# Gated cross-attention with an expert layer: first-half exponentials kept in PSUM, four score banks and two job banks

### Which function is being tuned?

```python
def xattn(x, context, ...):
    xn = layer_norm(x, ln_g, ln_b)
    cn = layer_norm(context, cln_g, cln_b)
    q = (xn @ Wq).reshape(b, n, HEADS, DIM_HEAD).transpose(0, 2, 1, 3) * scale
    kv = cn @ Wkv
    k, v = kv[..., :DIM_HEAD], kv[..., DIM_HEAD:]
    attn = softmax(einsum('bhid,bjd->bhij', q, k), axis=-1)
    out = einsum('bhij,bjd->bhid', attn, v).transpose(0, 2, 1, 3).reshape(b, n, INNER) @ Wo
    ff = xn @ Wff1
    h, gate = ff[..., :FF_INNER], ff[..., FF_INNER:]
    return out + silu(gate) * h @ Wff2

def ffn(x, router_w, w1, w2):
    xf = x.reshape(-1, d)
    probs = softmax(xf @ router_w.T, axis=-1)
    topv, topi = top_k(probs, 2)
    topv = topv / (topv.sum(axis=-1, keepdims=True) + 1e-09)
    cw = (one_hot(topi, e) * topv[..., None]).sum(axis=1)
    h = gelu(einsum('td,edh->teh', xf, w1), approximate=False)
    return einsum('te,ted->td', cw, einsum('teh,ehd->ted', h, w2))

x = x + tanh(g_xattn[0]) * xattn(layernorm(x), ctx_1024, ...)
x = x + tanh(g_ffn[0]) * ffn(layernorm(x), ...)
```

### Which lines change?

The fp32 exponential of a step's first half is written over the scores it was computed from, in PSUM, and VectorE subtracts from there, now all 512 columns of the first half; GpSimd has the 512 columns of the second half, whose fp32 exponential still goes to `P32` in SBUF. Scores have four banks (two steps of two halves), side jobs have two. A first-half bank is free for new scores once VectorE's subtract of two steps before is done; a second-half bank once ScalarE's exponentials are. ScalarE no longer waits for the subtracts before its fp32 pass over the first half. The expert steps are changed in the same way.

```diff
-SRING = 3
-JRING = 3
-LOWD = 384
+SRING = 4
+JRING = 2
...
-        P32 = sb("P32", [P, 2, GC])
+        P32 = sb("P32", [P, 2, CH])
...
                         nc.scalar.activation(PH[0:kp, s % PRING, 0:CH], half_bank(s, 0)[0:kp, :], ACT.Exp,
                                              scale=SCALE).then_inc(exp_done, 1)
-                        if s >= 2:
-                            act.wait_ge(lo_dve, s - 1)
-                            act.wait_ge(lo_pool, s - 1)
-                        nc.scalar.activation(P32[0:kp, s % 2, 0:CH], half_bank(s, 0)[0:kp, :], ACT.Exp,
+                        nc.scalar.activation(half_bank(s, 0)[0:kp, :], half_bank(s, 0)[0:kp, :], ACT.Exp,
                                              scale=SCALE).then_inc(exp_done, 1)
...
-                    nc.gpsimd.tensor_tensor(PL[0:kp, s % PRING, LOWD:GC], P32[0:kp, s % 2, LOWD:GC],
-                                            PH[0:kp, s % PRING, LOWD:GC], ALU.subtract).then_inc(lo_pool, 1)
+                    nc.gpsimd.tensor_tensor(PL[0:kp, s % PRING, CH:GC], P32[0:kp, s % 2, :],
+                                            PH[0:kp, s % PRING, CH:GC], ALU.subtract).then_inc(lo_pool, 1)
...
-                    dve.tensor_tensor(PL[0:kp, s % PRING, 0:LOWD], P32[0:kp, s % 2, 0:LOWD],
-                                      PH[0:kp, s % PRING, 0:LOWD], ALU.subtract).then_inc(lo_dve, 1)
+                    dve.tensor_tensor(PL[0:kp, s % PRING, 0:CH], half_bank(s, 0)[0:kp, :],
+                                      PH[0:kp, s % PRING, 0:CH], ALU.subtract).then_inc(lo_dve, 1)
...
-                    if 2 * s + u >= SRING:
-                        pe.wait_ge(exp_done, 2 * (2 * s + u - SRING + 1))
+                    if s >= 2:
+                        if u == 0:
+                            pe.wait_ge(lo_dve, s - 1)
+                        else:
+                            pe.wait_ge(exp_done, EXPS * (s - 1))
...
-                        if half == 0 and k == LOWD // P:
+                        if half == 1 and k == 0:
 
                             pe.wait_ge(lo_pool, s + 1)
```

More of the change, by code:

```diff
@@ L232, in build @@
         acc = sb("acc", [P, B, N])
-        silu = P32[:, 0, :].rearrange("p (k n) -> p k n", n=CH)
+        silu = P32
         ffh = O_sb[:, :, :, :].rearrange("p a t c -> p a (t c)")
@@ L550, in exps @@
                             act.wait_ge(lo_pool, s - 1)
-                        nc.scalar.activation(P32[0:kp, s % 2, CH:GC], half_bank(s, 1)[0:kp, :], ACT.Exp,
+                        nc.scalar.activation(P32[0:kp, s % 2, :], half_bank(s, 1)[0:kp, :], ACT.Exp,
                                              scale=SCALE).then_inc(exp_done, 1)
@@ L559, in gelus @@
                         nc.scalar.activation(hid_hi[:, q % 2, 0, :], half_bank(NS + q, 0), ACT.Gelu).then_inc(gelu_done, 1)
[L560 to L565, removed]
+                        nc.scalar.activation(half_bank(NS + q, 0), half_bank(NS + q, 0), ACT.Gelu).then_inc(gelu_done, 1)
                     else:
@@ L572, in gelus @@
                             act.wait_ge(lo_pool, NS - 1 + q)
-                        nc.scalar.activation(P32[:, q % 2, CH:GC], half_bank(NS + q, 1), ACT.Gelu).then_inc(gelu_done, 1)
+                        nc.scalar.activation(P32[:, q % 2, :], half_bank(NS + q, 1), ACT.Gelu).then_inc(gelu_done, 1)
                 exps(0, 0)
@@ L665, in _ @@
                     pool.wait_ge(gelu_done, 4 * q + 4)
-                    nc.gpsimd.tensor_tensor(hid_lo[:, q % 2, 1, :], P32[:, q % 2, CH:GC], hid_hi[:, q % 2, 1, :],
+                    nc.gpsimd.tensor_tensor(hid_lo[:, q % 2, 1, :], P32[:, q % 2, :], hid_hi[:, q % 2, 1, :],
                                             ALU.subtract).then_inc(h_lo_pool, 1)
@@ L924, in low_probabilities @@
                     dve.wait_ge(exp_done, EXPS * s + 2)
-                    dve.tensor_tensor(PL[0:kp, s % PRING, 0:LOWD], P32[0:kp, s % 2, 0:LOWD],
-                                      PH[0:kp, s % PRING, 0:LOWD], ALU.subtract).then_inc(lo_dve, 1)
+                    dve.tensor_tensor(PL[0:kp, s % PRING, 0:CH], half_bank(s, 0)[0:kp, :],
+                                      PH[0:kp, s % PRING, 0:CH], ALU.subtract).then_inc(lo_dve, 1)
                 def low_hidden(q):
                     dve.wait_ge(gelu_done, 4 * q + 2)
-                    dve.tensor_tensor(hid_lo[:, q % 2, 0, :], P32[:, q % 2, 0:CH], hid_hi[:, q % 2, 0, :],
+                    dve.tensor_tensor(hid_lo[:, q % 2, 0, :], half_bank(NS + q, 0), hid_hi[:, q % 2, 0, :],
                                       ALU.subtract).then_inc(h_lo_dve, 1)
@@ L1241, in expert_in @@
                         pe.wait_ge(job_bank(here)[1], here // JRING + 1)
-                    if 2 * q + u >= SRING:
-                        pe.wait_ge(gelu_done, 2 * (2 * q + u - SRING + 1))
+                    if u == 0:
+                        pe.wait_ge(*((h_lo_dve, q - 1) if q >= 2 else (lo_dve, NS - 1 + q)))
                     else:
-                        pe.wait_ge(exp_done, 2 * (2 * (NS + q) + u - SRING + 1))
+                        pe.wait_ge(*((gelu_done, 4 * (q - 1)) if q >= 2 else (exp_done, EXPS * (NS + q - 1))))
                     cols = tokens_of(b)
```

### What does the profiler show before the change?

One profiled execution on the slowest core, in us unless ns is written; L12 is line 12 of the kernel. 1 busy time (PEld: TensorE's weight loads), 2 busy tenths in 40 slices (PEclk: granted clock), 3 DMA queues, 4 the chain that ended last, 5 costly groups with the idle time before them and its releaser, 6 DMA issues.

```text
span 422.8 us, 9650 instructions; the slowest of 8 cores (416.4 to 422.8 us)
## 1 busy us (share of the span) xinstructions
PE 353.8 (84%) x3786; PEld 280.0 (66%) x3786; DVE 334.6 (79%) x690; ACT 297.7 (70%) x574; POOL 204.1 (48%) x167
## 2 busy tenths in 40 slices
PE   0369898788988888999999899998787859979784
PEld 0336566566876666787888687786565638968783
DVE  3776879899879888986976987888968998574844
ACT  1465267577888798799887699898586757636771
POOL 8102255385768455555664555657343633223322
PEclk9997969899999999999999999999889898989998
DMA  7342029110010011001001000100000000000000
GB/s 188 95 84 83 2 55 308 39 26 2 2 27 2 2 39 30 2 2 26 2 2 27 2 2 6 22 2 2 3 2 0 2 3 2 0 2 0 2 14 12
DMA packets 6505, 11.86 MB, mean 28 GB/s; under 512 B 1338, under 2 KB 4156, under 8 KB 6460
## 3 DMA queue, kind: packets, MB, share of 16 engines
q1 hardware_dynamic: 5372, 7.05, 6.9%
q0 software_dynamic: 1056, 4.19, 3.5%
q10 hardware_dynamic: 32, 0.00, 0.0%
HBM read 8.00 MB, written 0.26 MB: 20 GB/s over the span
## 4 chain that ended last, share of the span: by engine, by line
PE 50%; DVE 25%; ACT 7%; issue 6%; DVEq 4%; POOL 4%; DMA 2%; POOLq 2%; SPq 1%; ACTq 0%
PE PS L1202 8%; PE PS L1118 7%; PE PS L1203 6%; DVE cm L883 6%; DVE PL L925 5%; PE PS L1226 4%; PE PS L1269 4%; PE PS L1230 3%; PE PS L1228 3%; PE PS L1252 3%; POOL PL L655 3%; PE PS L1067 2%; DMA wkv_sb<-Wkv_dram 2%; PE PS L1016 2%; ACT PH L547 2%
## 5 line engine op out<-in xcount | busy, mean ns | idle before, releaser
L655 POOL TENSOR_TENSOR PL<-P,PH 128x640 f16<-128x640 f32 (+1 forms) x104 | 150.5, 1448 | 121.9 <-ACT P L551 121.6
L883 DVE TENSOR_REDUCE cm<-PS 128x1 f32<-128x400 f32 x224 | 118.3, 565 | 12.6 <-PE PS L1118 11.1
L1226 PE MATMUL PS<-VH,PH 128*128 128x65 f16 (+1 forms) x832 | 91.1, 198 | 17.9 <-DVE PL L925 13.7
L1226 PEld LDWEIGHTS PS<-VH,PH 128*128 128x128 f16 (+1 forms) x832 | 76.0, 99 | 41.3 <-DVE PL L925 20.4
L1202 PE MATMUL PS<-QH,K 128*128 128x512 f32 (+1 forms) x208 | 98.5, 473 | 3.5 <-ACT P L551 3.4
L925 DVE TENSOR_TENSOR PL<-P,PH 128x384 f16<-128x384 f32 (+1 forms) x104 | 77.4, 745 | 20.0 <-ACT P L543 18.7
L1228 PE MATMUL PS<-VL,PH 128*128 128x64 f16 (+1 forms) x832 | 89.9, 195 | 0.0
L1230 PE MATMUL PS<-VH,PL 128*128 128x65 f16 (+1 forms) x832 | 89.6, 196 | 0.0
L1203 PE MATMUL PS<-QL,K 128*128 128x512 f32 (+1 forms) x208 | 84.7, 407 | 0.0
L547 ACT ACTIVATE PH<-PS 128x512 f16<-128x512 f32 (+1 forms) x104 | 63.1, 607 | 25.9 <-PE PS L1203 25.1
L1118 PE MATMUL PS<-K,QH 128*128 128x400 f32 x224 | 71.0, 372 | 10.8 <-DVE cm L883 9.1
(11 more groups left out here) (179 smaller groups left out, 562.1 us busy)
## 6 DMA issues: line engine op xcount, KB each, us to landing
w_raw<-w_dram POOLq DMA_DIRECT2D x2, 2048.0 KB, 16.3
QH<-QH SPq DMA_DIRECT2D x8, 256.0 KB, 2.9
K<-K SPq DMA_DIRECT2D x2, 416.0 KB, 3.8
ctx_sb<-ctx_dram SPq DMA_DIRECT2D x2, 384.0 KB, 3.9
ctx_sb<-ctx_dram SPq DMA_DIRECT2D x1, 768.0 KB, 5.7
wq_sb<-Wq_dram SPq DMA_DIRECT2D x1, 512.0 KB, 9.2
w_raw<-Wff_dram SPq DMA_DIRECT2D x1, 512.0 KB, 7.0
wo_sb<-Wo_dram SPq DMA_DIRECT2D x1, 512.0 KB, 9.9
```

What stands on the lines that cost most here:

```text
L655: nc.gpsimd.tensor_tensor(PL[0:kp, s % PRING, LOWD:GC], P32[0:kp, s % 2, LOWD:GC], PH[0:kp, s % PRING, LOWD:GC], ALU.subtract).then_inc(lo ...
L883: dve.tensor_reduce(cm[:, m // MC, m % MC:m % MC + 1], bank[:, 0:MCHUNKS[m % MC][1]], AX.X, ALU.max).then_inc(free, 1)
L1226: pe.matmul(O[:, half, o0:o0 + DH + 1], hi, VH[0:kp, b, kt, :], start=(kt == 0 and k == 0), stop=False, skip_group_check=True)
```

### How fast was the old version?

| | before |
|---|---|
| time, median of 3 runs | 423.88 us (423.79 to 435.63) |
| profiled execution, its time and span | 424.52 us, 422.8 us |
| TensorE (PE) busy | 353.8 us, 84% |
| VectorE (DVE) busy | 334.6 us, 79% |
| ScalarE (ACT) busy | 297.7 us, 70% |
| GpSimd (POOL) busy | 204.1 us, 48% |
| chain that ended last | PE 50%, DVE 25%, ACT 7%, issue 6% |

### What happened to the run time?

New time over old: 1.0273, so slower.

| | before | after |
|---|---|---|
| time, median | 424.11 us (10 runs) | 435.38 us (9 runs) |
| ratio to before | | 1.0273 (1.0251 to 1.0295) |
| span of the profiled execution | 422.8 us | 434.0 us |

What follows compares the result with a forecast made beforehand. In the attention steps TensorE and VectorE were taken as nearly full and holding each other up, so their coupling decides. 424 + 11 (lost job bank) - 3 (VectorE's subtract) - 4 (fourth score bank) = 428 us, range 413 to 441 us.

Steps and rivals of the forecast that it cites:

- the write-back: Attention steps: VectorE's 512-column subtract from PSUM takes 687 ns against 749; 6 us less over 96 steps, half credited, 3 us.
- the fourth score bank: Attention steps: scores' waits for ScalarE's exponentials, 6.0 us in 7 times, mostly go; a gain of 4 us.
- the price of the lost bank: Row maxima: with two job banks, 38 waits for a reduction each grow 565 ns, 21 us; 11 us stay as loss.
- Half of the 21 us: Row maxima: about half of the 21 us would only come forward from the wait for the following subtract; 11 us stay.
- GpSimd's share: Attention steps: GpSimd's subtract gets shorter; credited with nothing.
- The new wait of scores for the subtract: Scores wait for the subtract of two steps before, where the weighing would soon wait for it anyway; nothing added.
- The strongest way to the other side, 412 us: Attention steps: VectorE sets the pace, bank loss is nothing, both 6 us gains count fully; over 2% faster had chance 0.20.

### Why was the prediction wrong?

The forecast was 428 us, most likely within 2% of the kernel before; 435.4 us was measured. The direction and the kind of cause were right, and the time lies in the range of 413 to 441 us, but the loss came out near three times the forecast (11.3 us against 4).

- **The main cause is the job bank that went to the scores**, the third of the PSUM banks for TensorE's side jobs, above all the row maxima that VectorE reduces. With that bank taken away alone the kernel took 442.3 us against 424.1 us, 18.3 us more. With the write-back and its even split of columns alone, and three banks each, it took 416.6 us, 7.5 us less. With the banks moved (4 and 2) and no write-back it took 441.6 us, and the full change 435.4 us. Taken in this order the steps are +18.3 us for the lost bank, -0.7 for the fourth score bank, and -6.2 for the write-back with all that came with it (the even split, ScalarE's missing waits, the expert steps); the forecast had +11, -4 and -3.
- **The step that failed is the price of the lost bank, 11 us.** It was taken as today's 38 waits of maxima for a reduction, each longer by one reduction of 565 ns (21 us), of which half would only come forward from the wait for the subtract. In the run with this bank alone taken away the waits did not get longer; they became more. Weight loads waited 85 times in place of 38 for a reduction, 41.5 us in place of 20.0, about half a microsecond each as before. That this growth of 21.5 us nearly equals the 21 us of the forecast is luck. Matched step by step, 32 of the 85 waits, 18.7 us, came in steps that had held no such wait: of the 31 steps with three maxima 19 held one, where it was 5. In one such step three banks let TensorE run 2.29 us with no wait of a maximum; with two, in the changed kernel, the third maximum stands still 0.41 us and the step lasts 2.57 us. A list of today's waits cannot show these.
- **A second thing was put at nothing**: other side jobs also hold a job bank while ScalarE and VectorE empty it. In weight loads maxima waited 16.9 us for them with the bank alone taken away, 18.8 us in the changed kernel, and 0.7 us before. With such jobs kept in a bank of their own, and the maxima on two, the spans of cores at an undisturbed clock (granted clock above 0.93) grew by 14.0 us; with two banks for everything they grew by 19.6 us on another chip. So at least 5.6 us of the loss belong to these jobs, and at most 14.0 us to the maxima alone.
- **Half of the 21 us was taken off, and that half nearly came, but more than 21 us had grown.** With the bank alone taken away the weighing's wait for the subtract fell by 8.5 us in weight loads (20.4 to 11.9). But the waits of the maxima, for reductions and other jobs together, grew by 37.7 us (20.7 to 58.4), and VectorE itself starved: 33.6 us of waiting for maxima in place of 11.1.
- **The fourth score bank was credited with 4 us and gave 0.7 us**, no more than runs of one kernel differ. The waits that it was to remove did vanish; most of that time came back as longer waits for GpSimd's subtract (2.3 to 5.2 us) and for one kind of side job (2.7 to 4.7 us).
- **The write-back was credited with 3 us and gave 6 to 7.5**, which hid part of the two misses above. VectorE's subtract came out as forecast (682 ns; 687 was taken), 6.4 us less over 96 steps (71.9 to 65.5). GpSimd's share was credited with nothing; but the even split alone, with no write-back, made cores at an undisturbed clock 3.2 us faster, although VectorE's subtracts became longer by it (749 to 800 ns). So that gain is put down to GpSimd's shorter subtracts (1442 to 1254 ns); through which wait it comes was not shown.
- **The new wait of scores for the subtract was put at nothing, and no run speaks against it.** In the kernel with the write-back alone they wait 27.5 us for it in weight loads, and that kernel is the fastest. What this wait costs by itself was not measured.
- **The strongest way to the other side, 412 us, failed at its condition**, that VectorE sets the pace in nearly all steps. In the step with three maxima that was followed in the changed kernel, VectorE (0.91 and 0.43 us) and TensorE (0.41 us) waited for each other.

### What carries over to other kernels?

When a ring of buffers between two nearly full engines loses one, don't multiply the waits of today: go through the timeline of a typical step and count how many buffers are in flight at its busiest place. If that is the present number of buffers, expect new waits in such steps, on both engines (here in 19 of 31 such steps, where it was 5). Count also what else uses the ring, and how long it holds a buffer. And a wait that vanishes from the list is a gain only if its engine has nothing to wait for right behind it; the fastest kernel here (416.6 us) had the longest waits of scores for the subtract (27.5 us in weight loads).

### What did the runs show of the hardware?

VectorE's subtract from SBUF depends on what GpSimd does at the time, and the one that takes an operand from PSUM does not. Shortest, median and longest, by line, before (384 columns, both operands in SBUF):

```profile
L925 DVE TENSOR_TENSOR PL<-P,PH x104: 515/559/1762, 59.4 to 350.8; 128x384 f16<-128x384 f32 x96, 65x384 f16<-65x384 f32 x8
```

After (512 columns, one operand in PSUM):

```profile
L916 DVE TENSOR_TENSOR PL<-PS,PH x104: 647/681/693, 61.9 to 359.3; 128x512 f16<-128x512 f32 x96, 65x512 f16<-65x512 f32 x8
```

Before, the mean of 749 ns stands far above the median of 559 ns, with single ones of up to 1762 ns; after, all lie between 647 and 693 ns. Of the 96 subtracts of 128 rows before, the 23 that ran clear of any GpSimd instruction took 515 to 559 ns, and the 73 that overlapped one 517 to 1762 ns, 813 ns on the average; after, both kinds lie between 647 and 693 ns. The Trainium skill's page "SBUF — State Buffer", section "Who interferes with whom", says that a VectorE instruction with two SBUF inputs contends with a GpSimd instruction that reads SBUF; the traces agree: the spread of 515 to 1762 ns is gone with one input in PSUM, while GpSimd's subtract still reads SBUF. So a mean of such rows is a mix of two cases, and can't be scaled by columns: from SBUF 384 columns took 749 ns on the average, 512 columns 800 ns.

ScalarE writes its fp32 exponential over its own source in PSUM at no extra price: 621 ns in the changed kernel for 128 x 512 of the first half, and 627 ns into SBUF before.
